# Products of ones on TensorE ahead of the first rows, a third PSUM bank for one weight piece, and first transposes begun tile by tile

**Profile.** How to read it: one execution, slowest core, us unless ns; L and a number is a source line. 1 busy time by engine, 2 the same in 40 slices (tenths; PEclk the granted TensorE clock), 3 DMA queues, 4 the chain that set the end, 5 groups by cost and what they waited for, 6 DMA issues and landing times.

```text
span 726.4 us, 13037 instructions
## 1 busy us (share of the span) xinstructions
PE 707.4 (97%) x3800; PEld 575.9 (79%) x3800; DVE 625.1 (86%) x1503; ACT 574.9 (79%) x1097; POOL 240.9 (33%) x389
## 2 busy tenths in 40 slices
PE   6899999999999999999999999999999999999998
PEld 4678788788788877778888888888868887887886
DVE  3678887999999989967689899899889989998996
ACT  2676777988988899777777777777778889888885
POOL 1355464000003200015757767767660000610000
PEclk9999999999999999999999999999999999999999
DMA  8000012655455445400000000000165555555661
GB/s 254 25 2 3 5 37 73 225 182 180 174 180 191 169 175 179 147 0 2 1 1 1 4 3 1 9 4 1 32 201 189 175 194 193 205 190 168 224 193 56
DMA packets 29380, 77.19 MB, mean 106 GB/s; under 512 B 4899, under 2 KB 9726, under 8 KB 29310
## 3 DMA queue, kind: packets, MB, share of 16 engines
q1 hardware_dynamic: 28980, 76.29, 31.0%
q10 hardware_dynamic: 330, 0.08, 0.0%
HBM read 73.73 MB, written 2.62 MB: 105 GB/s over the span
## 4 chain that ended last, share of the span: by engine, by line
PE 49%; DVE 2%; issue 1%; POOL 1%; ACT 1%; DVEq 0%; POOLq 0%; ACTq 0%
PE ps L1685 4%; PE ps L1687 4%; PE ps L1686 4%; PE ps L1717 4%; PE ps L1718 4%; PE ps L1719 4%; PE ps L1933 3%; PE ps L1739 3%; PE ps L1740 3%; PE ps L1741 3%; PE ps L1956 2%; PE ps L1991 2%; PE ps L1942 2%; PE ps L1968 1%; PE ps L1948 1%
## 5 line engine op out<-in xcount | busy, mean ns | idle before, releaser
L711 ACT ACTIVATE s_ring<-ps,b1T 128x512 f32<-128x512 f32 x256 | 171.3, 687 | 36.3 <-PE ps L1719 35.0
L1182 DVE SCALAR_TENSOR_TENSOR s_ring<-s_ring,top_col,r_all 128x1024 f32<-128x1024 f32 x128 | 165.7, 1295 | 19.6 <-ACT s_ring L711 18.8
L1194 DVE TENSOR_TENSOR s_lo<-s_ring,s_hi 128x1024 fp32r<-128x1024 f32 x126 | 153.4, 1218 | 1.9 <-ACT s_hi L717 1.9
L717 ACT ACTIVATE s_hi<-s_ring 128x1024 fp32r<-128x1024 f32 x128 | 135.1, 1055 | 9.1 <-DVE s_ring L1182 8.2
L1685 PE MATMUL ps<-s_hi,w_hi 128*128 128x512 f32 x256 | 101.7, 397 | 2.2 <-DVE s_lo L1194 2.1
L1717 PE MATMUL ps<-ffn_hi,w_hi 128*128 128x512 f32 x256 | 103.6, 405 | 0.2 <-ACT s_ring L711 0.2
L1687 PE MATMUL ps<-s_hi,w_lo 128*128 128x512 f32 x256 | 101.3, 396 | 0.0
L1719 PE MATMUL ps<-ffn_hi,w_lo 128*128 128x512 f32 x256 | 101.1, 395 | 0.0
L1718 PE MATMUL ps<-ffn_lo,w_hi 128*128 128x512 f32 x256 | 101.1, 395 | 0.0
L1686 PE MATMUL ps<-s_lo,w_hi 128*128 128x512 f32 x256 | 100.8, 394 | 0.0
L1685 PEld LDWEIGHTS ps<-s_hi,w_hi 128*128 128x128 f32 x256 | 48.1, 188 | 16.6 <-DVE s_lo L1194 5.6
(11 more groups left out here) (265 smaller groups left out, 1550.9 us busy)
## 6 DMA issues: line engine op xcount, KB each, us to landing
r_all<-route_dram SPq DMA_DIRECT2D x128, 512.0 KB, 3.9
out_dram<-X SPq DMA_DIRECT2D x7, 256.0 KB, 4.6
X<-in_L_attn_a_x_dram SPq DMA_DIRECT2D x1, 1536.0 KB, 9.3
rows_f<-route_dram SPq DMA_DIRECT2D x48, 32.0 KB, 3.0
w_rows<-in_L_ffn_mlp_w_dram SPq DMA_DIRECT2D x1, 1024.0 KB, 7.9
route_dram<-route_cols SPq DMA_DIRECT2D x64, 8.0 KB, 1.5
X<-in_L_attn_a_x_dram SPq DMA_DIRECT2D x2, 256.0 KB, 5.6
ssm_rows<-in_L_attn_b_W_in_dram SPq DMA_DIRECT2D x1, 384.0 KB
```

The costliest lines, as they stand in the source:

```text
L711: eng.activation(s_ring[q % NR][:, e % 2, :], h_bank(F, b, e), ACT.Silu, bias=b1T[:, e:e + 1], scale=ALPHA).then_inc(F["act"], 1)
L717: eng.activation(s_hi[q % NR][:, :, :], s_ring[q % NR][:, :, :], ACT.Copy).then_inc(F["hi"], 1)
L1182: eng.scalar_tensor_tensor(out=s_ring[q % NR][:, :, :], in0=s_ring[q % NR][:, :, :], scalar=top_col[:, 0:1], in1=r_all[q % NR][:, :, :], o ...
L1194: eng.tensor_tensor(s_lo[q % NR][:, :, :], s_ring[q % NR][:, :, :], s_hi[q % NR][:, :, :].bitcast(F32), ALU.subtract).then_inc(F["lo"], 1)
```

**Timings so far.**

| what | value |
|---|---|
| device time, median of 3 | 727.11 us (726.46 to 727.13) |
| profiled execution: its own time, and its span in the trace | 728.14 us, 726.4 us |
| TensorE busy | 707.4 us, 97% of the span |
| VectorE, ScalarE, GpSimd busy | 625.1, 574.9, 240.9 us |
| granted TensorE clock, mean of the span | 0.999 |

**Task.**

```python
h = layernorm(x)                                # (8, 512, 128)
q, k, v = split(h @ w_qkv.T)                    # each 128 wide
p = softmax(q @ k.T / sqrt(8))                  # 512 x 512 for each sequence
x = x + swap_axes(p @ v) @ w_proj.T + b_proj
h = layernorm(x)
t = rmsnorm(h) * scale
route = top4_softmax(t @ gate_w.T + gate_b)     # 16 experts
for e in range(16):
    acc += route[e] * (swiglu(t @ mlp1_w[e].T + b1[e]) @ mlp2_w[e].T + b2[e])
x = x + h + acc
x = x + mamba2(layernorm(x))
x = x + moe(layernorm(x))                       # as above
```

**Change tried.** TensorE runs eight products of a 128x128 tile of ones as soon as GpSimd has filled that tile, and five more after the first weight products; they write bank 7, which nothing reads before piece 0 overwrites it. The first turn of `xn` waits for each tile of rows by itself and not for all four. Piece 4 (the first of `w2`) goes to bank 6, after the first `v` has been copied out of it, so pieces 4 and 5 no longer wait for the piece before them; the second `v_proj`, which also writes bank 6, waits for piece 4.

```diff
--- before.py
+++ after.py
@@ -256,6 +256,7 @@
 
         PREP3 = 5
         PREP = ((0, 2), (2, 5), (7, 5))
+        PIECE_BANK = {1: 5, 3: 5, 4: 6}
         B1 = NH + NJ + 2
         PH = len(PE_TILES)
 
@@ -672,7 +673,7 @@
                 if not isinstance(b, int) or b >= len(PREP) or k >= PREP[b][1]:
                     return
                 n = PREP[b][0] + k
-                at = bank(5 if n in (1, 3) else 7)
+                at = bank(PIECE_BANK.get(n, 7))
                 quad = n % 4
                 experts = slice(4 * quad, 4 * quad + 4)
                 if n < NE // 2:
@@ -681,7 +682,7 @@
                     eng.activation(w1_hi[:, experts, :], at.rearrange("d (e i) -> d e i", e=4),
                                    ACT.Copy).then_inc(prep2_hi, 1)
                 elif n < NE // 2:
-                    eng.activation(w2_hi[:, experts, :], bank(7).rearrange("i (e h) -> i e h", e=4),
+                    eng.activation(w2_hi[:, experts, :], at.rearrange("i (e h) -> i e h", e=4),
                                    ACT.Copy, scale=(LIMIT + 1.0) / ALPHA).then_inc(prep2_hi, 1)
                 elif n < NE // 2 + PH:
                     j = n - NE // 2
@@ -1157,7 +1158,7 @@
                     eng.tensor_tensor(w1_lo[:, experts, :], at.rearrange("d (e i) -> d e i", e=4),
                                       w1_hi[:, experts, :].bitcast(F32), ALU.subtract).then_inc(prep2_sb, 1)
                 elif n < NE // 2:
-                    eng.scalar_tensor_tensor(out=w2_lo[:, experts, :], in0=bank(7).rearrange("i (e h) -> i e h", e=4),
+                    eng.scalar_tensor_tensor(out=w2_lo[:, experts, :], in0=at.rearrange("i (e h) -> i e h", e=4),
                                              scalar=(LIMIT + 1.0) / ALPHA, in1=w2_hi[:, experts, :].bitcast(F32),
                                              op0=ALU.mult, op1=ALU.subtract).then_inc(prep2_sb, 1)
                 elif n < NE // 2 + PH:
@@ -1547,6 +1548,12 @@
 
         @block.tensor
         def _(eng):
+            def idle_products(count):
+                for _ in range(count):
+                    eng.matmul(bank(7)[:, 0:P], ones[:, :], ones[:, :], start=True, stop=True)
+
+            eng.wait_ge(consts, 2)
+            idle_products(8)
             eng.wait_ge(consts, N_CONST)
             eng.wait_ge(w_attn, 3 * 16)
             eng.matmul(bank(0)[:, 0:D], qkv_rows[:, 0, :], qkv_rows[:, 1, :], start=True, stop=True).then_inc(prep_ps, 1)
@@ -1563,9 +1570,12 @@
                            stop=True).then_inc(S1["scores"], 1)
 
             def xn_turn(b):
-                wait(eng, S1["xn"], NT * b + NT)
+                if b:
+                    wait(eng, S1["xn"], NT * b + NT)
                 wait(eng, S1["q"], b)
                 for r in range(NT):
+                    if b == 0:
+                        eng.wait_ge(S1["xn"], r + 1)
                     mm = eng.transpose(bank(4)[:, r:SEQ:NT], xn[:, r, :], ident[:, :])
                 mm.then_inc(S1["xnT_ps"], 1)
 
@@ -1577,6 +1587,8 @@
                 wait(eng, S1["xnT"], b + 1)
                 wait(eng, S1["x1"], b - 1)
                 wait(eng, S1["v"], b)
+                if b == 1:
+                    eng.wait_ge(prep2_sb, 5)
                 for t in range(NT):
                     mm = eng.matmul(bank(6)[:, t * D:(t + 1) * D], xnT[:, par, t * P:(t + 1) * P], wvT, start=True, stop=True)
                 mm.then_inc(S1["v_ps"], 1)
@@ -1630,14 +1642,18 @@
                 if not isinstance(b, int) or b >= len(PREP) or k >= PREP[b][1]:
                     return
                 n = PREP[b][0] + k
-                at = bank(5 if n in (1, 3) else 7)
+                at = bank(PIECE_BANK.get(n, 7))
                 if n == 0:
                     eng.wait_ge(w_one, 16)
                 if n == NE // 4:
                     eng.wait_ge(w_ffn, 32)
                 if n == 2 or n == 3:
                     wait(eng, prep2_sb, n - 1)
-                elif 1 < n <= NE // 2:
+                elif n == 4:
+                    wait(eng, S1["v"], 1)
+                elif n == 5:
+                    wait(eng, prep2_sb, 3)
+                elif 5 < n <= NE // 2:
                     wait(eng, prep2_sb, n)
                 if n < NE // 2:
                     rows = (w1_rows, w2_rows)[n // 4]
@@ -1828,6 +1844,7 @@
 
             def step(i, odd, first, second, third, fourth):
                 if i == -1:
+                    idle_products(5)
                     xn_turn(0)
                     eng.wait_ge(w_vecs, 6 * 16)
                     eng.matmul(bank(2)[:, 0:VEND], ones[0:1, :], vec_row[0:1, 0:VEND], start=True,
```

**Estimate beforehand.** TensorE was taken to bound the kernel soon after the change's stretch. About 2.9 us from the first chain and 1.0 us from the third bank, at most 3.9 us together, led to 723.3 us, range 721.6 to 725.4 us.

**After the run.** New time over old: 0.9960, so close to no change.

The change makes the kernel faster: 724.92 us median of 12 runs (723.21 to 726.56) against 727.61 us for the kernel before in the same session (726.46 to 728.4). The ratio is 0.9960, 95% interval 0.9951 to 0.9970, or 2.7 us. The profiled execution took 726.56 us, with a span of 724.8 us.

A forecast was written before the change was run, and what follows sets the result against it.

The forecast's parts named there:

- the first chain: From vector product over q, piece 0 and v to piece 1, second statistics and first exponentials: saves 2.9 us.
- The first turns run at half rate, and products of ones mend it: First turn of xn, 1.12 us against about 0.6, and first v products, 1.91 against 1.06, run slow after an idle start.
- I expect full rate from about 8 us on: TensorE: products of ones fill the idle 4.9 and 1.8 us ahead of the first turns, giving full rate from there.
- The third bank adds about 1.0 us: Piece 4: the bank removes its 2.27 us wait, but its weights' load limits the added gain to about 1.0 us.
- Piece 4 meets its weights near 18.8 us: Load issued behind piece 4's weights at 7.66 us lands 11.1 us later; piece 4 started at 22.66 us before.
- Time won early reaches the end nearly whole: TensorE is busy for all 10.00 us of a later attention window, so time won before about 25 us should last.
- Added products cost a few tenths at most: Thirteen products lie in idle time; cost arises where the second five, 0.48 us each at slow rate, meet rows at 8.04 us.

**Why the prediction was right, and where it was not.**

The prediction said 723.3 us, within 721.6 to 725.4, and faster. Measured were 724.92 us: the direction held, the time lies in the range, and the gain was 2.7 us (from 727.61 us) where 3.8 us were forecast.

**The main cause.** TensorE sets the time almost throughout (it is busy for 694.1 of the 704 us from 20 us on), and the change brings its work forward by two things. Products of ones raise its clock ahead of the first turns; added alone to the kernel before they took it from 727.87 to 726.95 us. The third bank removes a wait of 2.27 us ahead of piece 4, the first of the weights `w2` that TensorE transposes; with it and the first turn tile by tile, but no products, the kernel took 726.79 us. Together they give 2.7 us (the two alone add up to 2.0 us, within the intervals), and not the 3.8 us forecast. The largest single part of what is missing is the clock, which in some executions is won and then lost again. In the profiled one TensorE idles 1.48 us for the load of the scale column, the granted clock falls to 0.50 at about 10.6 us and is back near 14 us, and the q product takes 1.82 us and not 1.12. A second trace of the same kernel kept the clock, and from the second v product on it is 1.58 us ahead of the first. It had idled 1.64 us in the same place, so the idle stretch makes the fall possible and not certain.

How often that happens is read from the mean granted clock of an execution. Six of 18 executions of the change have 0.997 or 0.998; in the larger set of twelve, five such average 726.1 us and the others 724.4 us. With the idle time filled by seven more products, or with the vector product moved behind q, none of 17 has. If all 35 had the same chance of it, all six would fall among the 18 in about one case of 87. Only one of the six was traced, so where the other five lost the clock is inferred.

The sizes add up so. In the trace that kept the clock the first chain brought 2.34 us where 2.9 us were forecast, the third bank 1.22 us where 1.0 us was, and 0.47 us was given back near 225 to 277 us: 3.1 us, as the executions at full clock show (724.4 us against a mean of 727.5 us before). Five of twelve executions at 1.7 us more take 0.7 us from the mean, which leaves 2.4 us; the medians differ by 2.7 us. The medians alone do not show the fall: with the idle time filled the ratio to before was 0.9964 and 0.9947 on two chips, for the change as it is 0.9960 and 0.9951, and the intervals overlap.

**The first turns run at half rate, and products of ones mend it.** Right. The first turn of `xn` (the normalised rows) went from 1.12 to 0.60 us. Before, half rate showed only in durations, for the granted clock of its first stretch reads 1.00. The Trainium skill, in TensorE: Matmul & The Clock Gate, section What's actually happening, says that the throttled state is the default and that activity releases it. The trace agrees: with work from 1.20 us on, the turn at 7.77 us runs at the quicker rate.

**"I expect full rate from about 8 us on."** This is the step that failed. It took the clock, once up, as kept. It was argued that the quicker turn is lost, since the product behind it waits for its load in any case. That was right as to the time, but a wait is also time without work: as the turn ended sooner and the load came at 9.86 us and not at 9.44, the idle stretch grew from 0.28 to 1.48 us, and behind it the clock fell. The first chain, from the vector product over q and v to the first turned probabilities, was to save 2.9 us; it saved 0.76 us with the clock lost and 2.34 us with it kept (first probabilities turned at 19.78 us before, 19.02 and 17.44 us after). Of the 0.56 us still missing there, 0.50 us are the load, which came at 9.94 us in that trace.

**The third bank adds about 1.0 us.** The freed bank takes away the wait of piece 4. Right, and slightly small: between the turn of the first probabilities and the second v product it gave 1.22 us in both traces of the change. It also does what was not foreseen, and that was luck. With the products alone, one execution lost the clock around the 2.27 us wait, from 19.6 to 23 us, and 3.03 us of lead shrank to 1.41. The kernel before may have the same trouble: 7 of 34 executions of it show 0.998 and took 2.1 to 2.4 us more on average, while with the third bank and no products none of 12 did. Where its clock falls was not traced.

**Piece 4 meets its weights near 18.8 us.** The load issued behind them was to bound piece 4. Right where the clock was kept: it waited 0.78 us for the load and began at 18.88 us. With the clock lost it began at 19.52 us, and the load had landed. The load is one reason why work won earlier pays little: with the vector product behind q, q began 1.34 us sooner than with the idle time filled, the first probabilities were turned 0.76 us sooner, and behind the load 0.35 us was left. The load also moves by itself: in two executions of the kernel with the idle time filled piece 4 waited for it until 18.59 and until 19.36 us.

**Time won early reaches the end nearly whole.** Right but for 0.4 us, a term the sum did not have. Of 1.97 us, 1.57 were left after 277 us. VectorE lost this part at 225.43 us, in a wait of 0.37 us for GpSimd, whose small instructions on the scale values of the norms took 11.01 us there and 8.34 us before (the first of them 2.28 and 1.15 us); TensorE met it at 261.27 us in a wait of 0.49 us. Five of eight traces show this and lose 0.4 to 0.5 us, three show neither. That is read from traces; no run moved the instructions.

**Added products cost a few tenths at most.** Right. The eight ended at 4.98 us, where the first weight product began at 4.87 us before; the five ended at 7.94 us, and the last tile of rows was ready at 7.83 us. Without the products the first turn of `xn` began at 7.13 us and took 1.24 us, with them it began at 7.77 us and took 0.60 us: both end at 8.37 us.

**What to carry to other kernels.**

Work that only keeps TensorE busy must reach up to the real work with no idle stretch in between: look for the next wait behind the warm-up, above all one that grows because what stands before it got faster. Another cure is to move the waiting instruction behind ready work; with the vector product behind q all six runs lay within 0.4 us, and the median was 724.73 us against 725.37 us with the idle time filled on the same chip, a difference within the intervals. When a small change gives a spread of 3 us, sort the runs by their mean granted clock before explaining the median; what is left in each group wants a cause of its own.

**What the hardware showed that was not expected.**

- The clock can fall after a short idle stretch, and does not always. In the same kernel it fell after 1.48 us without work in one execution and stayed after 1.64 us in another; around a wait of 2.27 us it fell in the kernel before with the products added, and stayed in a trace of the kernel before itself, whose later turns took 0.60 us. The Trainium skill, in TensorE: Matmul & The Clock Gate, section What's actually happening, calls the point at which the clock rises run-variable; the traces show the same for its fall.
- One such fall, at 1.2 GHz from about 10.6 to 14 us, cost 1.58 us against a trace of the same kernel without it.
- A GpSimd instruction on 128x4 values, started 0.16 or 0.17 us behind a VectorE instruction, took 1.15 us in three traces and 2.28 or 2.29 us in five. Two traces of one kernel have 1.15 and 2.29 us.
- A VectorE instruction of 1.28 us took 1.58 to 2.07 us beside a GpSimd instruction with two SBUF inputs, which itself took 1.51 to 2.00 us. The Trainium skill, in SBUF — State Buffer, section SBUF: two separate sides, has a VectorE instruction with two SBUF inputs and a GpSimd instruction that reads SBUF take a shared port pair in turn, for whole instructions. The traces agree in kind: in both of the pairs shown the VectorE instruction ended 1.08 to 1.09 us after the GpSimd one.
